# Cross-attention and MoE block: the layer norm of two batches applied by ScalarE between exponentials, no longer by VectorE

## The diff under test

VectorE computes -mean / sqrt(var) of the four tiles in one small operation (nmr) and signals; ScalarE applies the norm as an activation with scale and bias per row, between the second and third part of the last step of batches 1 and 2 (which norm batches 0 and 1). The norm of batch 2, in the steps of batch 3, stays on VectorE. ScalarE's batch 3 leaves the loop. VectorE waits for the activations before it overwrites the means.

```diff
+            def norm_apply(b):
+
+                act.wait_ge(s_nmr, b + 1)
+                for j in range(TB):
+                    ins = act.activation(xn[:, TB * b + j, 0:D], xres[:, TB * b + j, :], ACT.Identity,
+                                         bias=nmr[:, j:j + 1], scale=rstd[:, j:j + 1])
+                ins.then_inc(s_xn, 1)
+
-            def exps(i):
+            def exps(i, normed=None):
 
                 for t in range(TB):
+                    if t == TB - 2 and normed is not None:
+                        norm_apply(normed)
                     act.wait_ge(s_pv, TB * i + t + 1)
...
             def batch_exps(b):
-                for g in range(NG):
+                for g in range(NG - 1):
                     exps(NG * b + g)
-
-            loop(act, 1, B, batch_exps)
+                exps(NG * b + NG - 1, b - 1)
+
+            loop(act, 1, B - 1, batch_exps)
+            for i in range(NG * (B - 1), NG * B):
+                exps(i)
...
+                            if g == 2 and with_wo and u == 9:
+                                dve.wait_ge(s_xn, B + b - 1)
                             if g == 2 and with_wo and u == 10:
                                 dve.wait_ge(s_ln, LN_X1 + N_LN * (b - 1) + TB)
                             scores_tile(n, bank, u, g % 2)
...
-                            if g == 3 and u == 9 and with_wo:
-                                norm_apply(LN_X1 + N_LN * b, 0, TB * (b - 1))
+                            if g == 3 and u == 7 and with_wo:
+                                dve.wait_ge(s_ln, LN_X1 + N_LN * b)
+                                dve.scalar_tensor_tensor(nmr[:, :], mv[:, 0:TB, 0], -1.0, rstd[:, 0:TB],
+                                                         ALU.mult, ALU.mult).then_inc(s_nmr, 1)
...
                         norm_stats(0, TB * (b - 1))
+                        dve.wait_ge(s_xn, B + b - 1)
                         dve.wait_ge(s_ln, LN_X1 + N_LN * (b - 1) + TB)
                         norm_means()
```

More of the change, by code:

```diff
@@ L82, in xattn_moe_kernel @@
         rstd = sb("rstd", [P, NT])
+        nmr = sb("nmr", [P, TB])
         aT = sb("aT", [P, NG // 2, S])
@@ L215, in xattn_moe_kernel @@
         s_xn = sem("s_xn")
+        s_nmr = sem("s_nmr")
         s_cTp = sem("s_cTp")
```

## The program it belongs to

```python
def _layernorm(x, axis=-1, eps=1e-05):
    m = jnp.mean(x, axis=axis, keepdims=True)
    v = jnp.var(x, axis=axis, keepdims=True)
    return (x - m) / jnp.sqrt(v + eps)

x = x + _L0_xattn_ref(_layernorm(x, axis=-1), ctx_1024, ctx_1024, Wq, bq, Wo, bo)
x = x + _L0_ffn_ref(_layernorm(x, axis=-1), gate_w, gate_b, w1, b1, w3, b3, w2, b2, sw1, sb1, sw3, sb3, sw2, sb2)
```

## Baseline

| what | value |
|---|---|
| median of 3 runs | 547.92 us |
| the profiled execution, its own time | 550.58 us |
| its span in the profile | 548.8 us |
| PE busy | 494.9 us (90%) |
| DVE busy | 378.8 us (69%) |
| ACT busy | 243.3 us (44%) |
| L958, row maxima on DVE | 161.5 us, 256 of 673 ns |
| L761, exponentials on ACT | 135.4 us, 256 of 600 ns |

### Its profile

The page is one execution under the profiler, slowest core; times in us unless marked ns, Lnnn a source line. Parts: engine busy times, 40 slices in busy tenths (PEclk is TensorE's granted clock), DMA queues, the critical chain, the costliest instruction groups (busy, mean ns, idle before and its releaser), DMA issues. The chain is left out here.

```text
span 548.8 us, 9501 instructions
## 1 busy us (share of the span) xinstructions
PE 494.9 (90%) x2297; PEld 261.4 (48%) x2298; DVE 378.8 (69%) x950; ACT 243.3 (44%) x504; POOL 132.3 (24%) x153
## 2 busy tenths in 40 slices
PE   3999689999999999999999999899999999999920
PEld 2445222223322332232554755567777777777710
DVE  6856699899899989986549583156556655665517
ACT  2576557666566656667433322223332333233300
POOL 5365312421010100100000577202222222222210
PEclk9999789999999999999999999899999999999975
DMA  8789623343223222300029984112222222222139
GB/s 264 196 243 222 233 76 68 90 96 86 62 75 69 68 67 68 70 1 2 0 92 367 297 283 156 59 39 58 58 74 61 58 58 75 60 58 58 59 119 359
DMA packets 45932, 61.78 MB, mean 113 GB/s; under 512 B 9353, under 2 KB 39026, under 8 KB 45906
## 3 DMA queue, kind: packets, MB, share of 16 engines
q1 hardware_dynamic: 42498, 52.09, 35.1%
q0 software_dynamic: 3408, 9.38, 4.5%
HBM read 41.56 MB, written 19.76 MB: 112 GB/s over the span
## 5 line engine op out<-in xcount | busy, mean ns | idle before, releaser
L958 DVE TENSOR_REDUCE nmax<-ps 128x1 f32<-128x512 f32 x256 | 161.5, 673 | 18.7 <-PE ps L1404 18.3
L761 ACT ACTIVATE arena<-ps 128x512 f32<-128x512 f32 x256 | 135.4, 600 | 75.4 <-PE ps L1504 74.3
L1622 PE MATMUL ps<-arena,work 128*128 x312 | 105.3, 461 | 0.0
L1504 PE MATMUL ps<-arena 114*128 114x512 bf16 x256 | 96.4, 386 | 3.9 <-ACT arena L761 2.8
L1404 PE MATMUL ps<-arena 112*128 112x512 bf16 x256 | 97.8, 392 | 2.3 <-DVE nmax L958 2.3
L677 POOL DMA_INDIRECT results<-work,token x39 | 37.4, 959 | 143.6 <-DVE work L1305 143.6
L1428 PE MATMUL ps<-arena 128*32 128x512 f32 x512 | 68.2, 604 | 1.0 <-DVE tA L980 1.0
L1622 PEld LDWEIGHTS ps<-arena,work 128*128 128x128 f32 x312 | 54.7, 190 | 20.9 <-issue 2.5
L1504 PEld LDWEIGHTS ps<-arena 114*128 114x128 bf16 x256 | 24.8, 98 | 81.2 <-ACT arena L761 49.1
L1639 PE MATMUL ps<-arena,work 128*128 (+1 forms) x234 | 57.1, 379 | 0.7 <-ACT work L839 0.7
L832 ACT ACTIVATE work<-work 128x352 f32<-128x352 f32 x39 | 19.4, 497 | 73.6 <-DVE work L1288 73.6
(11 more groups left out here) (157 smaller groups left out, 561.7 us busy)
## 6 DMA issues: line engine op xcount, KB each, us to landing
arena<-q_parts SPq DMA_DIRECT2D x32, 192.0 KB, 3.9
arena<-k_parts SPq DMA_DIRECT2D x32, 192.0 KB, 4.1
arena<-in_L_ffn_w SPq DMA_DIRECT2D x16, 352.0 KB
work<-slot_rows SPq DMA_DIRECT2D x39, 130.0 KB, 2.3
arena<-results SPq DMA_DIRECT2D x8, 512.0 KB, 8.0
arena<-in_L_ffn_b SPq DMA_DIRECT2D x2, 1408.0 KB
xres<-in_x SPq DMA_DIRECT2D x4, 512.0 KB, 6.9
work<-in_ctx SPq DMA_DIRECT2D x4, 512.0 KB, 6.4
```

The lines of the kernel that those rows point to most:

```text
L761: act.activation(probs[:, GH * (t % 2) + j, :], ps[:, BS2 + S2_BANK[n], :], ACT.Exp, scale=SCALE).then_inc(s_exp, 1)
L958: dve.tensor_reduce(nmax[:, par, u:u + 1], ps[:, BR + bank, :], AX_X, ALU.max, negate=True).then_inc(s_rc, 1)
L1504: pe.matmul(ps[:, BS2 + S2_BANK[n], :], k_st[0:SR + 2, g, j, P * t:P * t + P], q_st[0:SR + 2, g, j, :], start=True, stop=True).then_inc(s_ ...
L1622: ins = pe.matmul(ps[:, 1 + 2 * par + half, 0:F], xbT[:, par, k, :], w13_sb[:, ex, k, F * half:F * half + F], start=(k == 0), stop=(k == K ...
```

## Expected

The prediction took VectorE and TensorE to be both busy throughout where the change acts. TensorE's loss less VectorE's relief, 2 x (0.7 - 0.52) = +0.4 us, gave 548.1 us, range 546.4 to 549.5.

## Measured

The kernel now needs 1.2% more time.

The changed kernel took 556.24 us (median of 4 runs, 554.85 to 557.7) against 547.94 us: 8.3 us more. The ratio on record is 1.0121 with a 95% interval of 1.0092 to 1.015; it is estimated from the runs and isn't the quotient of the two medians (1.0151), so the loss is 6.6 us by the one and 8.3 us by the other. The same holds for the ratios of the experiments. The profiled execution after took 554.85 us with a span of 553.1 us; the one of before took 550.58 us and was slower than its median, with a span of 548.8 us.

A forecast was written before the change was run, and what follows sets the result against it.

The forecast's parts named there:

- VectorE's norm delays TensorE by only 0.52 us a batch and the rest of its 1.37 us is hidden: VectorE at the norm of batches 0 and 1: dropping four normalisations returns at most 0.52 us a batch, 1.0 in all.
- The activations go in where ScalarE idles 0.78 us, ahead of the group of exponentials that starts at 170.13 us in the trace of before: ScalarE in the norm's step: only 0.78 us idle before the next group, so those exponentials start 1.0 us late.
- The new operation on VectorE costs 0.15 us and nothing hangs on it: VectorE at the norm: gains one 128x4 operation, estimated at 0.15 us from like ones; no wait for its result counted.
- Four activations take 4 x 0.45 = 1.8 us: ScalarE at the norm: four activations of 256 columns, 384 ns each plus about 0.1 us for the bias, 1.8 us.
- No table load for an identity between exponentials: ScalarE at the norm: no table load expected, as none stands where L787's identity follows the exponentials.
- TensorE loses 0.7 us to exponentials 1.0 us late, as its fourth tile waits for the first of them, which leaves +0.2 us a batch: TensorE's score banks: fourth tile, due about 171.0, waits for the first exponential's end at 171.75 instead of 170.75; some 0.7 us.
- Later stages are untouched: Stages of the kernel after the changed part: no change in time expected.

## Afterwards

### Why the prediction was wrong

The prediction was 548.1 us, within half a per cent of before; measured were 556.24 us, 8.3 us more than before (ratio 1.0121).

The step that failed was where the new work goes in and whether its operand is there: the prediction put four activations into a gap of ScalarE one part too late in the step, and had no term for the wait for nmr.

**The main cause.** In the step that carries the norm, ScalarE is to do it ahead of the exponentials of the third of the step's four parts. It gets there when it has finished the second part, but its operand nmr (-mean / sqrt(var), computed by VectorE) comes from VectorE, in order behind the row maxima and the last step of 1/sqrt, and is 2.30 us away. Then come 2.0 us of activations. The gap in which ScalarE would have idled anyway is 1.27 us, so the exponentials start 3.02 us late; TensorE, with three score banks, stops for 2.58 us, twice, and each of these steps grows from 12.1 to 14.6 us. That is 5.0 of the 8.3 us. That the place does it is shown by moving the same four activations one part later, where nmr has been there for over a microsecond: the loss shrank from a ratio of 1.0121 to one of 1.0032, although the last batch stayed written out. And that it is the wait and the work in a row is shown by adding them to the kernel before one at a time and together: the wait alone made the exponentials 0.99 us late, stopped TensorE for 0.58 us and made the step 0.5 us longer (ratio 1.0011); four like activations alone made them 0.57 us late, with a stop of 0.15 us and a step 0.07 us longer (1.0018); both, with the norm still on VectorE, made them 2.81 us late, with a stop of 2.38 us, and the kernel slower by a ratio of 1.0177, as the changed kernel itself on that chip (1.0176). The gap hides most of either one but not the second behind the first. As VectorE kept the norm in the last of these, the loss doesn't come from what VectorE no longer does.

In that execution TensorE had been granted full clock in the 14 us before the first stop, with no gap over 0.28 us. The Trainium skill ("TensorE: Matmul & The Clock Gate", section "What's actually happening") says that the throttled clock is the default and that activity releases it; the two levels in these traces, 0.50 and 1.00 of full speed, agree. That it fell behind some of the stops and not all, at the same 2.58 us, is measured here; what decides it was not tested. Nor does it take a stop of that length: with nothing changed but ScalarE's last batch written out, the clock fell to 0.50 at 267 us, where no stop in the 10 us before had been longer than 0.81 us.

**The rest.** In the first profile 1.34 us more fell in the last batch, about 0.8 of it to another fall of the clock. The written-out code alone gave a ratio of 0.9996 (0.997 to 1.0022), so it can't carry the loss. That VectorE waits for the activations before it overwrites the means costs nothing: no wait for them stands in the profile after.

**Step by step.**

- *VectorE's norm delays TensorE by only 0.52 us a batch and the rest of its 1.37 us is hidden.* Nothing contradicts it as an upper bound, but no run took the norm away from VectorE and nothing else. With the norm left on VectorE, a step grew by 0.08 us less than TensorE's stop in it (0.50 for 0.58 with the wait alone, 0.07 for 0.15 with the work alone). In the changed kernel, with the norm gone from VectorE, it is the same 0.08 (2.50 for 2.58): no relief shows there. With the activations one part later it is 0.34 and 0.22. In the changed kernel VectorE itself stood idle for 1.69 us in the stop, so it had the time for its norm anyway.
- *The activations go in where ScalarE idles 0.78 us, ahead of the group of exponentials that starts at 170.13 us in the trace of before.* Wrong, the step that failed first. I took the place where VectorE's norm stood in time (169.13 us) for ScalarE's. The group at 170.13 is the fourth part; the code puts the activations before the third, which starts at 167.28 behind 1.27 us of idle time. The transpose of the row maxima (L1411 at 163.85), which stands in the second part only and splits its group of exponentials into one and three, would have told them apart in the timeline.
- *The new operation on VectorE costs 0.15 us and nothing hangs on it.* The 0.15 us are right (0.14 to 0.15), the second half is the costliest omission: the sum had no term for when nmr is there. The rows to read it were in the trace of before: the last step of 1/sqrt started at 167.23, the third part's exponentials at 167.28, and nmr still had a row maximum between itself and that step.
- *Four activations take 4 x 0.45 = 1.8 us.* Slightly low: each takes 588 ns, four overlapping ones 2.07 us, and 2.0 us pass from their start to that of the next group. I had added 0.1 us for the bias to the reading of a plain copy, and nothing for the scale per row. The Trainium skill ("ScalarE: Activation LUTs", section "What ACT_TABLE_LOAD costs") gives 186 ns and 0.833 ns a column, about 93 ns more for each operand per partition, and an overlap of 93 ns. An estimate by that page is 585 ns for one and 2.06 us for four, with which the trace agrees (588 ns and 2.07 us).
- *No table load for an identity between exponentials.* Right: none stands there.
- *TensorE loses 0.7 us to exponentials 1.0 us late, as its fourth tile waits for the first of them, which leaves +0.2 us a batch.* For the place that I meant, measured with the activations one part later: 1.04 us late, as worked out, but TensorE stops for 1.13 and 1.14 us, and the steps are 0.79 and 0.92 us longer. The term was sized too small because of the wait in it. The score banks go round in threes, except that the last tile of a step has bank 1 (`S2_BANK = [n % 3 for n in range(GH * TB - 1)] + [1]`), the bank of the second tile of that part. So it waits for the second exponential, not the first; with the activations there that one ran from 172.31 to about 172.92 us, and the tile started at 172.97. The total for that placement is +1.7 us, not +0.4.
- *Later stages are untouched.* Nearly. ScalarE's written-out last batch costs some 0.5 us in its steps (13.31 for 13.20, 13.93 for 13.69, 13.45 for 13.27 where the clock holds), too little for the timing to show (ratio 0.9996).

### What to carry to other kernels

Before moving work to an engine with spare time, find two things on the timeline at the very instruction of the insertion: how long that engine idles there, and when the last operand comes from the engine that makes it. An idle gap is spent once: a late operand and the work behind it add up, and what goes beyond the gap is paid by everyone behind, while either alone may be nearly free. Where a ring of buffers is short, read from the kernel which transfer frees the buffer that the producer needs next: one tile on an irregular bank waits for the second exponential here, not the first. A stop of TensorE can also be followed by a lower clock, as here behind five of six stops of 2.4 to 2.6 us, so its price can be more than its length.

### What I had not expected of the hardware

The same 2.58 us stop of TensorE, after nearly uninterrupted matmuls at 2.4 GHz, was followed by full clock once (step of 14.60 us) and by 1.2 GHz three times (16.10, 17.25, 17.42 us) in two executions of one program. One stop's price thus varies by up to 2.8 us (17.42 - 14.60), as much as the runs of this kernel within one set differ (554.85 to 557.7). And the clock also fell where no stop in the 10 us before was longer than 0.81 us, in the kernel with nothing but ScalarE's last batch written out (a step of 15.16 us there, 13.69 in the trace of before).

Most groups of exponentials in the written-out last batch started 0.06 us later after their matmul than in the loop (idle before them 0.39 us against 0.33, or 1.31 against 1.25; one had 1.65 in both). What makes these 0.06 us was not tested.
